# Attention in a node chain: two units of values weighed back to back

**Profiler page.** One profiled execution on the slowest core, in us unless ns is written; L12 is line 12 of the kernel. 1 busy time (PEld: TensorE's weight loads), 2 busy tenths in 40 slices (PEclk: granted clock), 3 DMA queues, 4 the chain that ended last, 5 costly groups with the idle time before them and its releaser, 6 DMA issues.

```text
span 3773.6 us, 76801 instructions
## 1 busy us (share of the span) xinstructions
PE 3499.5 (93%) x22284; PEld 1580.0 (42%) x22284; DVE 2883.2 (76%) x5857; ACT 2720.9 (72%) x4962; POOL 1427.1 (38%) x1236
## 2 busy tenths in 40 slices
PE   5888898888668999999999999999999999999997
PEld 2555555555333333333333333333333333333333
DVE  4666656566337888888888888878888888888884
ACT  3555555556317888887788888878888888888886
POOL 2333333333233343444433344444333444343432
PEclk8999999999759999999999999989999999999999
DMA  1000000000133444444343434433443443434331
GB/s 29 10 17 17 9 17 9 17 12 13 42 55 55 66 61 61 62 76 70 63 64 60 68 61 74 72 63 61 62 66 60 75 72 65 69 60 61 62 60 35
DMA packets 165015, 191.53 MB, mean 51 GB/s; under 512 B 34657, under 2 KB 89057, under 8 KB 164593
## 3 DMA queue, kind: packets, MB, share of 16 engines
q1 hardware_dynamic: 150208, 184.19, 29.9%
q10 hardware_dynamic: 14384, 2.07, 0.3%
HBM read 23.59 MB, written 8.44 MB: 8 GB/s over the span
## 4 chain that ended last, share of the span: by engine, by line
PE 60%; DVE 4%; ACT 3%; issue 3%; POOL 1%; SPq 0%; DMA 0%; ACTq 0%; DVEq 0%; POOLq 0%
PE b_ps L1438 23%; PE b_ps L1467 18%; PE b_ps L1420 5%; PE b_ps L1511 3%; DVE b_mx L1189 3%; PE b_ps L1519 2%; PE b_ps L1505 2%; PE b_ps L1491 2%; PE b_ps L1498 2%; ACT b_nrows L1336 1%; ACT b_prob L1304 1%; PE b_ps L1475 1%; PE b_ps L1452 1%; ACT b_xi L1283 1%; DVE b_stats L1153 1%
## 5 line engine op out<-in xcount | busy, mean ns | idle before, releaser
L1189 DVE TENSOR_REDUCE b_mx<-b_ps 128x1 f32<-128x512 f32 x3072 | 1955.1, 683 | 332.9 <-PE b_ps L1438 308.7
L1304 ACT ACTIVATE b_prob<-b_ps 128x512 f32<-128x512 f32 x3072 | 1661.2, 595 | 310.2 <-PE b_ps L1452 300.9
L1438 PE MATMUL b_ps<-b_kst,b_qst 48*128 48x512 f32 x3072 | 1151.8, 454 | 30.9 <-DVE b_mx L1189 26.3
L1452 PE MATMUL b_ps<-b_qst,b_kst 50*128 50x512 f32 x3072 | 1148.0, 450 | 2.6 <-ACT b_prob L1304 2.6
L1438 PEld LDWEIGHTS b_ps<-b_kst,b_qst 48*128 48x128 f32 x3072 | 473.3, 188 | 899.9 <-DVE b_mx L1189 718.5
L1467 PE MATMUL b_ps<-b_prob,b_vaug 128*32 128x512 f32 x6144 | 828.6, 612 | 0.0
L1071 POOL TENSOR_TENSOR b_qp<-b_qf,b_splitter 128x512 f32<-128x512 f32 x96 | 99.9, 1040 | 1063.0 <-ACT b_qf L1320 1063.0
L1452 PEld LDWEIGHTS b_ps<-b_qst,b_kst 50*128 50x128 f32 x3072 | 475.2, 186 | 19.5 <-ACT b_prob L1304 14.0
L514 DVE TENSOR_TENSOR a_hidden<-a_ps,a_dec 128x512 f32<-128x512 f32 x256 | 174.7, 690 | 232.1 <-PE a_ps L734 129.3
L610 ACT ACTIVATE a_absd<-a_ps 128x512 f32<-128x512 f32 x256 | 152.5, 596 | 214.7 <-PE a_ps L723 214.0
L1467 PEld LDWEIGHTS b_ps<-b_prob,b_vaug 128*32 128x32 f32 x6144 | 121.2, 108 | 270.9 <-issue 179.8
(11 more groups left out here) (215 smaller groups left out, 4750.3 us busy)
## 6 DMA issues: line engine op xcount, KB each, us to landing
b_kst<-b_kp SPq DMA_DIRECT2D x576, 128.0 KB, 4.4
b_qst<-b_qp SPq DMA_DIRECT2D x576, 128.0 KB, 4.4
a_x<-in_x SPq DMA_DIRECT2D x16, 256.0 KB, 3.0
x_mid<-a_xn SPq DMA_DIRECT2D x16, 256.0 KB, 2.3
b_xi<-x_mid SPq DMA_DIRECT2D x16, 256.0 KB, 2.8
b_xo<-x_mid SPq DMA_DIRECT2D x16, 256.0 KB, 2.7
out<-b_hx SPq DMA_DIRECT2D x16, 256.0 KB, 2.3
a_modb<-mod_rows SPq DMA_DIRECT2D x16, 192.0 KB, 3.5
```

The lines of the kernel that those rows point to most:

```text
L1189: ve.tensor_reduce(mx[s % 2][:, k // CH, k % CH:k % CH + 1], s1_bank[(PAIRS * s + k) % SRING], AX.X, ALU.max).then_inc(max_done.sem, 1)
L1304: ac.activation(prob[n % PRING][:, k % 4, :], s2_bank[(PAIRS * s + k) % SRING], ACT.Exp).then_inc(exp_done.sem, 1)
L1438: pe.matmul(s1_bank[(PAIRS * s + k) % SRING], qst[s % RING][rows, h % 4, c * P:(c + 1) * P].bitcast(FP32R), kst[s % RING][rows, h % 4, :]. ...
L1452: pe.matmul(s2_bank[(PAIRS * s + k) % SRING], kst[s % RING][rows, j, c * P:(c + 1) * P].bitcast(FP32R), qst[s % RING][rows, j, :].bitcast( ...
```

**Timings so far.**

| | before |
|---|---|
| time, median of 3 | 3796.12 us (3780.24 to 3800.51) |
| profiled execution | 3775.52 us, span 3773.6 us |
| busy share of the span | TensorE 93%, VectorE 76%, ScalarE 72%, GpSimd 38% |
| stretch 2000 to 2100 us, inside the chain | TensorE 99.57 us busy, VectorE 86.94, ScalarE 82.92, granted clock 1.00 |
| weighings, 6144 instructions | 828.6 us busy |
| scores by query / by key | 1151.8 / 1148.0 us busy (two at a time) |
| TensorE's weight loads for scores by query, waiting for the maximum, 1400 to 3700 us | 625.6 us in 899 waits |

**Computes.**

```python
def _mha(q, k, v, wq, wk, wv, wo):
    qh = (q @ wq).reshape(B, S, H, dh)
    kh = (k @ wk).reshape(B, S, H, dh)
    vh = (v @ wv).reshape(B, S, H, dh)
    scores = jnp.einsum('bqhd,bkhd->bhqk', qh, kh) / jnp.sqrt(jnp.asarray(dh, q.dtype))
    attn = jax.nn.softmax(scores, axis=-1)
    ctx = jnp.einsum('bhqk,bkhd->bqhd', attn, vh).reshape(B, S, d)
    return ctx @ wo
...
for c in range(NUM_NOD):
    ...
    o = _mha(q, k, v, Wq[c], Wk[c], Wv[c], Wo[c])
    nodes[c] = act_w[c] * o + q
```

**Modification.** Weighing moves from every odd half step to every fourth (1, 5, 9, 13), where two units are weighed one after the other. `prob` has a ring of four tiles instead of three. `vaug` has 17 columns a head (16 values and one of ones) and 15 more at the end; a matmul still takes 32 columns, and so reads the next head's first 15 values too. `ctxT` has no tile of its own: it lies in `ctxu[0]`, for which the copy of the first context waits for the output projection of the slot before.

```diff
-PRING = 3
+PRING = 4
...
-        vaug = [sb(f"vaug{i}", [P, CH, MH, 2 * DH]) for i in range(RING)]
+        vaug = [sb(f"vaug{i}", [P, CH, MH * (DH + 1) + DH - 1]) for i in range(RING)]
...
-        ctxn, ctxT = sb("ctxn", [P, CH, D]), sb("ctxT", [P, T])
+        ctxn, ctxT = sb("ctxn", [P, CH, D]), ctxu[0]
...
-                ac.activation(vaug[s % RING][:, :, :, 0:DH], misc.rearrange("p (c h d) -> p c h d", c=CH, h=MH), ACT.Copy).then_inc(v_ready.sem, 1)
+                ac.activation(vaug[s % RING][:, :, 0:MH * (DH + 1)].rearrange("p c (h w) -> p c h w", h=MH)[:, :, :, 0:DH], misc.rearrange("p (c h d) -> p c h d", c=CH, h=MH), ACT.Copy).then_inc(v_ready.sem, 1)
...
                 ac.wait_ge(ctx_turned.sem, ctx_turned.at(it, s - 1, g))
+                if g == 0:
+                    ac.wait_ge(o_raw.sem, o_raw.at(it, s - 1))
                 ac.activation(ctxu[g][:], ctx_bank, ACT.Copy).then_inc(ctx_out.sem, 1)
...
-                    ins = pe.matmul(ctx_bank[32 * j:32 * j + 32, :], vaug[s % RING][:, c, 4 * g + j, :], prob[(UNITS * s + u) % PRING][:, j, :],
+                    ins = pe.matmul(ctx_bank[32 * j:32 * j + 32, :], vaug[s % RING][:, c, (DH + 1) * (4 * g + j):(DH + 1) * (4 * g + j) + 2 * DH], prob[(UNITS * s + u) % PRING][:, j, :],
                                     start=(c == 0), stop=(c == CH - 1))
...
-                    if hs % 2 == 1:
+                    if hs % 4 == 1:
                         if hs > 1 and valid(t):
+                            weigh_values(it, t, hs // 2 - 2)
                             weigh_values(it, t, hs // 2 - 1)
                         if hs == 1 and ended(t, valid):
+                            weigh_values(it, t - 1, UNITS - 2)
                             weigh_values(it, t - 1, UNITS - 1)
```

More of the change, by code:

```diff
@@ L887, in spare_space @@
             return tile[:].rearrange("p j t -> p (j t)")[:, 0:n].rearrange("p (m n) -> p m n", n=D)
-        edge, edgeT, wkv = (spare_space(t, 2, NODES).rearrange("p (k c) n -> p k c n", k=2) for t in prob)
+        edge, edgeT, wkv = (spare_space(t, 2, NODES).rearrange("p (k c) n -> p k c n", k=2) for t in prob[0:3])
         small = prob[0][:].rearrange("p j t -> p (j t)")[:, 3 * T:4 * T]
```

**Outcome.** Slower: a run takes 6.1% more time than it did.

The changed kernel takes 4017.95 us (median of 4, 4012.63 to 4020.98) against 3788.18 us for the kernel before in the same comparison: ratio 1.0614, 95% interval 1.0588 to 1.0640, 230 us slower.

What follows compares the result with a forecast made beforehand. The prediction took TensorE to set the pace, with VectorE close behind. New waits of 1.2 us a slot against 0.5 us saved gave 0.7 us, times 96 about 65 us slower: 3860 us, range 3750 to 3925.

Steps and rivals of the forecast that it cites:

- TensorE sets the pace: Node chain: TensorE's instructions follow almost without gap; a slot of sixteen half steps takes about 26.3 us, 96 slots.
- The second of two adjacent weighings saves about 0.12 us of change-over: Adjacent weighing groups on TensorE: about 0.12 us saved four times a slot, 0.5 us a slot, 46 us in all.
- Layout, ring and copies move nothing: Ring, weights and copies move no other work; the added wait on the output projection is already past in TensorE's order.
- the fourth of the score pairs then in a row waits about 0.75 us for VectorE: Half steps 2 to 4: TensorE arrives after about 2.26 us, the bank is free after 3.0, a wait of some 0.75 us.
- New waits of 1.2 us a slot in all: Total new TensorE waits per slot, estimated at 1.2 us against 0.5 us saved: 0.7 us net.
- half steps 7, 8 and 12: Half steps 7 and 8 repeat the wait smaller; in 12 ScalarE falls behind; neither was given its own size.
- the wait for ScalarE: Half step 12: ScalarE, whose copies release the shared bank, falls behind; no separate size given.
- The other side: Ring and VectorE's idle time elsewhere absorb the bursts, only change-over counts: 3750 us; chance of over 0.5% faster 0.22.

**Why the prediction had the direction right and the size wrong.**

The forecast was 3860 us, 65 us slower, with 3925 us as its upper bound; measured were 4018 us, 230 us slower.

The main cause: TensorE, which stood idle for 0.11 us in a steady slot of 26.33 us before, stands idle for 2.02 us in one of 28.62 us after: it waits for the engines that read its banks. A single weighing every second half step used to give VectorE and ScalarE a microsecond to catch up between score matmuls. Taken away at one place and put into a block of 1.85 us at another, it leaves the readers behind in one place and idle in the other. With the layout, the ring of four and the shared tile kept and only the weighings put back, the kernel took 3791.68 us, ratio 1.0021 to the kernel before (0.9998 to 1.0044). With maxima and exponentials over half the columns and TensorE's order unchanged, a steady slot fell from 28.62 to 27.02 us, where the kernel before has 26.33 us. With two of the four blocks of a slot undone (single weighings again at half steps 3, 5, 11 and 13), the kernel was 84 us slower than the kernel before instead of 230.

Step by step:

- *TensorE sets the pace, and a slot of about 26.3 us is repeated 96 times.* This held: 2.29 us more in a steady slot, times 96, are 220 of 230 us.
- *The second of two adjacent weighings saves about 0.12 us of change-over, 0.5 us a slot.* Right: a block takes 1.85 us where two single weighings take 2.00, 0.15 us each time and 0.6 us a slot. The Trainium skill, "TensorEngine Tiling (Array Packing)", section "Key Properties", says that a change of tiling mode drains the engine. Scores (48 to 50 rows, 128 columns) and weighings (128 rows, 32 columns) alternate here, and the trace agrees in so far as 0.15 us is saved for each such change there and back; that a drain is what is saved no run shows.
- *Layout, ring and copies move nothing.* Right, by the ratio of 1.0021, to within some 17 us.
- *Where the weighing of half step 3 goes, the fourth of the score pairs then in a row waits about 0.75 us for VectorE, until 3.0 us after half step 2 began.* Right in mechanism, a little small: that pair began 3.09 us after half step 2, with VectorE ending the wait, and the quarter of half steps 2 to 5 holds 1.02 us of new waits.
- *New waits of 1.2 us a slot in all.* This is the step that failed; they come to about 2.9 us (2.29 us lost and 0.6 us saved). Beside the 0.75 us the sum left 0.45 us for half steps 7, 8 and 12 together, not worked out. In the trace the quarter of half steps 6 to 9 alone holds 0.47 us. The quarter of half steps 14 to 1 was left out altogether and holds as much. And the wait for ScalarE, named for half step 12 without a price of its own, is two waits in half steps 11 and 12, 0.28 and 0.46 us idle in the trace, in a quarter that holds 0.93 us of new waits.
- Why these came out too small: the sum priced only the place where VectorE was already late in the kernel before, half steps 2 to 4. But with three banks a row of four pairs waits even when the reader starts idle. VectorE had been idle for 0.47 us when it began with the pairs of half step 15. There the first pair begins at 2063.65, and the fourth at 2064.93, 1.28 us later: the time until a maximum starts, the maximum, and the way back. Without its 0.31 us of idle time the fourth would come after 0.97 us. Most of that price could have been read before the change: 0.53 us from a score matmul to its maximum, and about 0.65 us for the maximum.
- *The other side: the ring and VectorE's idle time absorb the bursts.* They did not. VectorE's idle time before maxima rose from 333 to 599 us, so the idle time was there, but during the blocks, when no bank was filled.

One belief formed after the result fell as well: that breaking up the rows of four pairs would give most of it back. With three products moved in between, the kernel still took 3997.29 us, and the wait of 0.31 us stood one half step later; the quarter of half steps 14 to 1 stayed at 7.11 us. So did a second one: that shorter maxima would give most of it back. With them alone a steady slot fell from 28.62 to 27.81 us only; with the exponentials shortened as well it fell to 27.02 us.

What stays open: with both readers made shorter, a steady slot is still 0.7 us longer than in the kernel before. TensorE stands idle for 0.74 us in it, of which 0.28 us are for the copy of the node's queries and 0.25 us for a maximum; no run takes these away. The kernel before was not run with both made shorter.

**What to carry to other kernels.**

When TensorE feeds other engines through a ring of few banks, the work between its bursts is not filler: it is the time in which the readers empty the ring. Before gathering it into larger blocks, price two things from the trace: a burst longer than the ring (start of the reader, one pass of it, way back, against the spacing of the matmuls) and each copy that hands a shared bank on, which needs as much cover as it takes. Here 0.15 us of change-over saved at each block did not pay for new waits of 0.5 to 1.0 us around it.

The Trainium skill, "Perfetto Trace Analysis", section "Optimization Strategy", advises to look for the gaps of the engine that matters and for the semaphore that ends each. Here the trace bears that out: the gaps carry the names of three releasers (maxima, the node's copy, the rows of maxima), and the busy share of VectorE alone (77% in the stretch 2000 to 2100 us, 87% before) would have cleared it.

**What the runs showed of the hardware that was not expected.**

An instruction of VectorE that is 0.17 us long took 0.57 us where it met one of GpSimd. In the stretch 1950 to 2250 us of three traces (the kernel before, the changed kernel, and the one with two blocks undone) all 22 instructions that split the maxima and started during the last step of GpSimd's query split took 0.56 to 0.58 us, and the other 44 took 0.17 to 0.18 us; the changed kernel has none of the long ones. No run takes GpSimd's work away, so that it is the cause is not shown.

Halving the columns of the maxima took steady slots of 26.33 us to 26.28 us in the kernel before, and still made that kernel 50 us faster. In the two traces 43 of 46 us lie in 26 slots around the three changes of round, where a slot of the kernel before takes 27 to 35 us. In the stretches 1700 to 1800 and 1800 to 1900 us, at the first of these places, the granted clock was 0.93 and 0.94, and with the shorter maxima 1.00 and 0.97. What of this is waiting and what is clock was not followed up.
